# Convolution taps of two of eight heads: from TensorE's projection to GpSimd

## What was changed

Positions 6 and 7 of the visiting order (heads 3 and 7) are `APART`: TensorE projects them with the plain weight (3 matmuls instead of 12 for q or k). ScalarE copies the projection into `raw`, with the last three columns of the previous batch kept in front, and writes the newest tap into `kq` by two copies with a scale per channel. For each of the three older taps GpSimd multiplies `raw`, shifted, by the tap into `tapped` and adds `tapped` to `kq`. ScalarE then applies silu in place ("curve"), and GpSimd squares as before. From batch 2 on these positions come first in a batch (`VISIT`) and count half in the planned times; in batches 0 and 1 they stay behind the other heads. Their weight preparation has one tap instead of four, the two heads' tap loads to all partitions fall away, and four small loads of taps (`tap_of`) come in.

```diff
+APART = (6, 7)
+VISIT = (6, 7, 0, 1, 2, 3, 4, 5, 8)
...
     "proj": {"act": 1.6, "pool": 2.6},
+    "curve": {"pool": 0.8},
...
+    def apart(t, b, pos):
+
+        for j in range(TAPS - 2, -1, -1):
+            put(t + 1.6 + 1.0 * (TAPS - 2 - j), "conv", b, (pos, j))
+        put(t + 5.0, "curve", b, pos)
+
     def project(b, at):
 
-        for pos in range(NSTEP):
-            put(at(pos), "begin", b, pos)
-            put((at(pos) + at(pos + 1)) / 2, "proj", b, pos)
-            if pos % 2:
-                put(at(pos + 1) + 2.5, "norm2", b, pos // 2)
+        for k, pos in enumerate(VISIT):
+            put(at(k), "begin", b, pos)
+            put((at(k) + at(k + 1)) / 2, "proj", b, pos)
+            if pos in APART:
+                apart((at(k) + at(k + 1)) / 2, b, pos)
+                if pos % 2:
+                    put(at(k + 1) + 7.0, "norm2", b, pos // 2)
+            elif pos % 2:
+                put(at(k + 1) + 2.5, "norm2", b, pos // 2)
...
+        cost = [0.0]
+        for pos in VISIT:
+            cost.append(cost[-1] + (0.5 if pos in APART else 1.0))
+        return lambda k: t + span * cost[k] / cost[-1]
...
+    first = START + 8.0
     for p in range(NSTEP // 2):
         for b in range(2):
             for k in range(2):
-                t = START + 3.4 * (4 * p + 2 * b + k)
-                put(t, "begin", b, 2 * p + k)
-                put(t + 1.6, "proj", b, 2 * p + k)
-            put(t + 6.5, "norm2", b, p)
+                pos = 2 * p + k
+                if pos in APART:
+                    t = first + 40.8 + 1.4 * (2 * b + k)
+                    put(t, "begin", b, pos)
+                    put(t + 0.7, "proj", b, pos)
+                    apart(t + 0.7 + 2.4 * b, b, pos)
+                else:
+                    t = first + 3.4 * (4 * p + 2 * b + k)
+                    put(t, "begin", b, pos)
+                    put(t + 1.6, "proj", b, pos)
+            put(START + 57.5 + 5.0 * b if pos in APART else t + 6.5, "norm2", b, p)
...
             def squares(b, pos):
                 if pos == NSTEP - 1:
                     return
-                pool.wait_ge(silu_done, proj_use[b, pos] + 1)
+                if pos in APART:
+                    pool.wait_ge(conv_done, conv_use[b, pos] + 1)
+                else:
+                    pool.wait_ge(silu_done, proj_use[b, pos] + 1)
...
+            def conv(b, at):
+
+                pos, j = at
+                k = APART.index(pos)
+                pool.wait_ge(silu_done, proj_use[b, pos] + 1)
+                n = n_tapped[0]
+                n_tapped[0] += 1
+                if n > 0:
+                    pool.wait_ge(added_done, n)
+                nc.gpsimd.tensor_tensor(tapped[:, :, :], raw[:, k, :, j:j + BT],
+                                        tap_of[:, 2 * k:2 * k + 2, j:j + 1].to_broadcast([P, 2, BT]), ALU.mult
+                                        ).then_inc(tapped_done, 1)
+                pool.wait_ge(tapped_done, n + 1)
+                kept = batch_of(b, HEADS[pos])
+                nc.gpsimd.tensor_tensor(kept, kept, tapped[:, :, :].rearrange("p w (n t) -> p n w t", t=C), ALU.add
+                                        ).then_inc(added_done, 1)
...
+                if pos in APART:
+                    k = APART.index(pos)
+                    if b == 0:
+                        act.wait_ge(consts, 2)
+                    else:
+                        act.wait_ge(added_done, adds_of[b - 1, pos])
+                        nc.scalar.activation(raw[:, k, :, 0:TAPS - 1], raw[:, k, :, BT:BT + TAPS - 1], ACT.Copy
+                                             ).then_inc(old_done, 1)
+                        act.wait_ge(old_done, conv_use[b, pos] + 1 - len(APART))
+                    nc.scalar.activation(raw[:, k, :, TAPS - 1:], proj_bank[n % 2][:, :].rearrange("p (w t) -> p w t", w=2),
+                                         ACT.Copy)
+                    for slot in range(2):
+                        last = nc.scalar.activation(batch_of(b, HEADS[pos])[:, :, slot, :], ps[:, :, slot, :], ACT.Copy,
+                                                    scale=tap_of[:, 2 * k + slot, TAPS - 1:TAPS])
+                    last.then_inc(silu_done, 1)
+                    return
                 nc.scalar.activation(batch_of(b, HEADS[pos]), ps, ACT.Silu, scale=1 / W_SCALE).then_inc(silu_done, 1)
+
+            def curve(b, pos):
+
+                act.wait_ge(added_done, adds_of[b, pos])
+                kept = batch_of(b, HEADS[pos])
+                nc.scalar.activation(kept, kept, ACT.Silu, scale=1 / W_SCALE).then_inc(conv_done, 1)
...
             def taps_of(b, pos, slot):
-                for j in range(TAPS):
+                dst = proj_bank[proj_use[b, pos] % 2][:, slot * BT:(slot + 1) * BT]
+                js = range(TAPS - 1, TAPS) if pos in APART else range(TAPS)
+                for j in js:
                     for n, (w_part, x_part) in enumerate(PARTS):
-                        last = mm(proj_bank[proj_use[b, pos] % 2][:, slot * BT:(slot + 1) * BT],
-                                  w_taps[:, 2 * pos + slot, w_part, j, :], x16[:, x_part, b * BT + j:(b + 1) * BT + j],
-                                  start=(j == 0 and n == 0), stop=(j == TAPS - 1 and n == len(PARTS) - 1))
+                        w = weight(pos, slot, w_part)
+                        last = mm(dst, w if pos in APART else w[:, j * P:(j + 1) * P],
+                                  x16[:, x_part, b * BT + j:(b + 1) * BT + j],
+                                  start=(j == js[0] and n == 0), stop=(j == TAPS - 1 and n == len(PARTS) - 1))
```

More of the change, by code:

```diff
@@ L62 @@
 NSTEP = len(HEADS) + 1
+APART = (6, 7)
+VISIT = (6, 7, 0, 1, 2, 3, 4, 5, 8)
+WHOLE = tuple(pos for pos in range(NSTEP) if pos not in APART)
 LN_EXP = "natural_log_exp_and_others"
@@ L115, in steady @@
     def steady(t, span):
-        return lambda pos: t + span * pos / NSTEP
+        cost = [0.0]
+        for pos in VISIT:
+            cost.append(cost[-1] + (0.5 if pos in APART else 1.0))
+        return lambda k: t + span * cost[k] / cost[-1]
     def relate(t, s, j):
@@ L167, in order @@
     cross(START + 125.0, 0, 0)
-    project(3, lambda pos: START + 102.0 + 4.0 * pos if pos < 6 else -9.0 + 18.0 * (pos - 6))
+    project(3, lambda k: START + 102.0 + 4.0 * k if k < 6 else -9.0 + 18.0 * (k - 6))
     for s in range(groups):
@@ L236, in post_ln_block @@
     on_pe = program(steps, "pe")
-    ring_use, proj_use, pair_use, logs_before = {}, {}, {}, {}
+    ring_use, proj_use, conv_use, adds_of, pair_use, logs_before = {}, {}, {}, {}, {}, {}
     for st in on_pe:
@@ L242, in post_ln_block @@
             proj_use[s, i] = len(proj_use)
+            if i in APART:
+                conv_use[s, i] = len(conv_use)
         elif name == "norm2":
             pair_use[s, i] = len(pair_use)
-            logs_before[s, i] = s if s >= 2 else 0
+            logs_before[s, i] = s if s >= 2 or i == max(APART) // 2 else 0
         if name in ("gate", "vals", "decay", "scores", "cross1", "cross2", "keys", "turn_o", "mix", "split",
@@ L249, in post_ln_block @@
     ring_steps = list(ring_use)
+    n_adds = 0
+    for name, s, i in program(steps, "pool"):
+        if name == "conv":
+            adds_of[s, i[0]] = n_adds + 1
+            n_adds += 1
     with ExitStack() as ctx:
@@ L273, in post_ln_block @@
         later = sb("later", [P, C])
-        w_taps = sb("w_taps", [P, NP, 2, TAPS, P], F16)
+        w_taps = sb("w_taps", [P, 2 * len(WHOLE), 2, TAPS, P], F16)
+        w_plain = sb("w_plain", [P, 2 * len(APART), 2, P], F16)
+        tap_of = sb("tap_of", [P, 2 * len(APART), TAPS])
+        raw = sb("raw", [P, len(APART), 2, TAPS - 1 + BT])
+        tapped = sb("tapped", [P, 2, BT])
         wg16 = sb("wg16", [P, 2, HV], F16)
@@ L379, in post_ln_block @@
         silu_done, sq_done, n2_done = sem("silu_done"), sem("sq_done"), sem("n2_done")
+        conv_done, old_done, tapped_done, added_done = sem("conv_done"), sem("old_done"), sem("tapped_done"), sem("added_done")
         ring_done = sem("ring_done")
@@ L407, in post_ln_block @@
         NCONST = 12
-        N_SMALL, N_W, N_MLP = 12, 3, 3
+        N_SMALL, N_W, N_MLP = 12 + 2 * len(APART), 3, 3
         def side(hh):
@@ L420, in chunk_heads, with weight, kind @@
             return ap[:, c * HH:(c + 1) * HH]
+        def weight(pos, slot, part):
+            if pos in APART:
+                return w_plain[:, 2 * APART.index(pos) + slot, part, :]
+            return w_taps[:, 2 * WHOLE.index(pos) + slot, part, :, :].rearrange("p j c -> p (j c)")
+        def kind(pos, slot):
+            return 1 - slot if HEADS[pos] < HH else slot
         def batch_of(b, h):
@@ L469, in _ @@
             sp.dma_start(wo[:, :, :], Wo.rearrange("(a p) n -> p a n", p=P)).then_inc(ld_small, 16)
+            for k, pos in enumerate(APART):
+                for slot in range(2):
+                    conv = (conv_k, conv_q)[kind(pos, slot)]
```

(46 more changed lines are left out.)

## What the kernel has to compute

```python
def _causal_dw_conv_silu(x, w):              # KS = 4 taps, one filter per channel
    y = conv_general_dilated(swapaxes(x, 1, 2), w[:, None, :], window_strides=(1,),
                             padding=[(KS - 1, 0)], feature_group_count=C)
    return silu(swapaxes(y, 1, 2))

q = _causal_dw_conv_silu(x @ Wq, conv_q).reshape(bsz, seq_len, H, KD)   # H = 8, KD = 128
k = _causal_dw_conv_silu(x @ Wk, conv_k).reshape(bsz, seq_len, H, KD)
v = _causal_dw_conv_silu(x @ Wv, conv_v).reshape(bsz, seq_len, H, VD)   # VD = 32
q = _l2norm(q)
k = _l2norm(k)
# per time step
state = a4 * (state - b4 * rk) + b4 * vk
o_t = einsum('bhvk,bhk->bhv', state, q_t)
# then rms norm, gate, Wo, layer norm, three dense layers of +-1 weights, layer norm
```

## The kernel as it stood

| what | value |
|---|---|
| median of 3 runs | 665.53 us (665.42 to 670.72) |
| profiled execution: time, span | 667.77 us, 666.0 us |
| granted TensorE clock, mean | 0.944 |
| TensorE matmul busy | 598.7 us (90%) |
| VectorE, ScalarE, GpSimd busy | 348.7 us (52%), 305.8 us (46%), 151.3 us (23%) |
| TensorE busy, 170 to 300 us and 300 to 420 us | 121.37 of 130.00 us and 112.44 of 120.00 us |
| TensorE busy on the projections (L1185) | 219.03 us, from 25.9 to 479.7 us |

### One profiled run, no edit

The page is one execution under the profiler, slowest core; times in us unless marked ns, Lnnn a source line. Parts: engine busy times, 40 slices in busy tenths (PEclk is TensorE's granted clock), DMA queues, the critical chain, the costliest instruction groups (busy, mean ns, idle before and its releaser), DMA issues.

```text
span 666.0 us, 21542 instructions
## 1 busy us (share of the span) xinstructions
PE 598.7 (90%) x9350; PEld 510.1 (77%) x9350; DVE 348.7 (52%) x885; ACT 305.8 (46%) x533; POOL 151.3 (23%) x169
## 2 busy tenths in 40 slices
PE   4669999996999998999999997999989799999997
PEld 3558877885787887878788886787778587788886
DVE  0784504494254669644445687435447956435442
ACT  3343258331246644664566545555544225345343
POOL 1055735232222221113213220141221001001000
PEclk8699999998697999899899998998989979999999
DMA  5820001102000110210000102100001020000000
GB/s 176 224 65 1 3 1 18 49 2 57 10 14 10 21 39 10 52 24 2 19 11 14 45 10 44 31 2 19 10 10 49 10 57 19 10 2 10 10 10 6
DMA packets 49039, 19.58 MB, mean 29 GB/s; under 512 B 38064, under 2 KB 45488, under 8 KB 48944
## 3 DMA queue, kind: packets, MB, share of 16 engines
q1 hardware_dynamic: 48944, 18.20, 11.6%
HBM read 12.94 MB, written 5.24 MB: 27 GB/s over the span
## 4 chain that ended last, share of the span: by engine, by line
PE 66%; DVE 16%; issue 9%; ACT 3%; DMA 3%; POOL 2%; SPq 2%; DVEq 0%; POOLq 0%
PE bank L1185 18%; PE bank L1210 8%; PE bank L1375 5%; PE recur_ps L1323 5%; DVE prod L977 4%; PE bank L1220 4%; DVE unit L980 3%; PE bank L1255 3%; PE recur_ps L1311 2%; PE bank L1282 2%; PE bank L1246 2%; PE bank L1256 2%; PE recur_ps L1333 2%; PE recur_ps L1292 2%; PE recur_ps L1300 2%
## 5 line engine op out<-in xcount | busy, mean ns | idle before, releaser
L1185 PE MATMUL bank<-x,w_taps 128*128 128x256 f16 x1728 | 219.0, 282 | 9.0 <-DVE w_taps L892 5.9
L1185 PEld LDWEIGHTS bank<-x,w_taps 128*128 128x128 f16 x1728 | 165.9, 100 | 42.5 <-issue 11.1
L608 POOL TENSOR_TENSOR sq<-kq 128x512 f32<-128x512 f32 x64 | 69.0, 1078 | 284.5 <-ACT kq L707 267.0
L707 ACT ACTIVATE kq<-bank 128x512 f32<-128x512 f32 x64 | 38.2, 597 | 78.6 <-PE bank L1185 78.4
L1210 PE MATMUL bank<-x,w_taps 128*128 128x256 f16 x576 | 73.9, 275 | 0.0
L1210 PEld LDWEIGHTS bank<-x,w_taps 128*128 128x128 f16 x576 | 52.8, 98 | 7.8
L980 DVE TENSOR_TENSOR unit<-unit,prod 128x30 f32<-128x30 f32 (+14 forms) x120 | 46.6, 389 | 4.1
L999 DVE TENSOR_TENSOR keyd<-bank,dend 128x512 f32<-128x512 f32 x32 | 22.1, 690 | 44.0 <-PE bank L1282 43.8
L977 DVE TENSOR_TENSOR prod<-unit 128x30 f32<-128x30 f32 (+14 forms) x120 | 42.6, 355 | 2.1
L638 POOL TENSOR_TENSOR state_g<-state,decay_end 128x256 f32<-128x256 f32 x32 | 20.4, 637 | 101.6 <-DVE state L1028 101.6
L1100 DVE SCALAR_TENSOR_TENSOR h<-bank,h 128x512 f16<-128x512 f32 x32 | 22.0, 687 | 38.8 <-ACT h L801 33.4
(11 more groups left out here) (150 smaller groups left out, 943.3 us busy)
## 6 DMA issues: line engine op xcount, KB each, us to landing
kq<-in_L_attn_conv_k SPq DMA_DIRECT2D x8, 256.0 KB, 8.7
kq<-in_L_attn_conv_q SPq DMA_DIRECT2D x8, 256.0 KB, 9.2
scratch<-nmat SPq DMA_DIRECT2D x64, 32.0 KB, 1.7
unit<-scratch SPq DMA_DIRECT2D x4, 512.0 KB, 3.4
scratch<-unit SPq DMA_DIRECT2D x16, 128.0 KB, 2.2
umat<-scratch SPq DMA_DIRECT2D x64, 32.0 KB, 2.0
nmat<-in_L_attn_x SPq DMA_DIRECT2D x4, 256.0 KB, 3.5
xres<-in_L_attn_x SPq DMA_DIRECT2D x16, 64.0 KB, 1.9
```

Of the source, the lines that this page charges most:

```text
L608: nc.gpsimd.tensor_tensor(sq[:, pos % 2, :].rearrange("p (n t) -> p n t", t=2 * C), src, src, ALU.mult).then_inc(sq_done, 1)
L707: nc.scalar.activation(batch_of(b, HEADS[pos]), ps, ACT.Silu, scale=1 / W_SCALE).then_inc(silu_done, 1)
L1185: last = mm(proj_bank[proj_use[b, pos] % 2][:, slot * BT:(slot + 1) * BT], w_taps[:, 2 * pos + slot, w_part, j, :], x16[:, x_part, b * BT ...
```

## Forecast, written ahead of the run

The prediction took TensorE to bound the kernel while projections last (93% busy). Sum: 665.5 + 16 at the start - 27 saved + 20 of stalls = 674.5 us; predicted 674 us, range 648 to 700.

## Timing with the edit

Change in run time: +11.7%.

The changed kernel takes 745.07 us (742.93 to 748.5, 4 runs) beside 666.87 us for the kernel before on the same chip: a ratio of 1.117 with a 95% interval of 1.110 to 1.124, so 78 us slower. Times are medians; a ratio compares runs in the chip's faster state alone, so it need not be the quotient of the two medians given. The profiled execution took 748.5 us with a span of 746.4 us and a granted TensorE clock of 0.895 instead of 0.944.

The account below looks back on a forecast made before the run.

Parts of the forecast that it names:

- the right sign: Whole kernel: predicted slower, 674 us; chances 0.50 slower by over 1%, 0.17 within 1%, 0.33 faster by over 1%.
- 16 at the start: Start: GpSimd's taps, squares and weight scalings hold TensorE at the norms; +16 us after a few microseconds of slack.
- 27 saved: Six later batches: shorter projections of the two heads save 27 us of TensorE.
- 20 of stalls: Later batches: ScalarE's waits and a slowed DVE stall TensorE 3 to 4 us per batch, 20 us in all.
- TensorE bounds the kernel, 93% busy, so 288 matmuls give 36.5 us: While projections last, 170 to 420 us: TensorE 93% busy is the bound; 288 matmuls at 127 ns are 36.5 us.
- The forecast of GpSimd's chain: Start: four heads' taps, four squares and two weight scalings, 37 us from about 74.5 us, to 111 instead of 87.
- The slack that turned the 24 us of the chain into 16: Start: a few microseconds of slack were taken to reduce the delay from GpSimd's end at 111 instead of 87 to +16 us.
- a step of 1.22 us for 0.40 us of work beside a GpSimd instruction: VectorE (DVE): an instruction that met a GpSimd one took 1.22 us instead of 0.40.
- up to 10 us per batch: Later batches: twelve more GpSimd instructions slow DVE by up to 10 us per batch.
- ScalarE's wait in its own order: Later batches: ScalarE waits for each head's taps some 4 us beyond the planned gap, twice per batch; the recurrence uses ScalarE.

## Looking back

### Why the prediction was wrong: the right sign and a time 71 us too short

The main cause of the 78 us: GpSimd's 96 tap instructions are a serial chain; GpSimd's own squares and masks stand behind it, and ScalarE and TensorE wait for it in their fixed orders. With these instructions and the waits for them left out, the kernel took 666.15 us, 0.998 (0.994 to 1.003) of the kernel before; with them it took 745.07. About half of the loss lies ahead of the recurrence and half in its first 20 chunks, and TensorE's shorter work paid for none of it. The forecast was 665.5 + 16 at the start - 27 saved + 20 of stalls; measured were 39.7 at the start, no saving, and 36.8 of stalls in chunks 0 to 20. The sign came out right although the saving failed, since both losses were under-sized.

- **"TensorE bounds the kernel, 93% busy, so 288 matmuls give 36.5 us": this step failed.** With that saving alone and nothing in its place the kernel took 671.95 us, 1.005 (1.0002 to 1.009) of the one before. The projections were 29.3 us shorter; 14.0 us went into the other matmuls, which ran at a lower granted clock (0.900 for 0.944 in the profiled runs; 0.900 to 0.913 in all ten runs, 0.935 to 0.959 in the kernel before on that chip), and 17.9 us into idle time of TensorE. The prediction read a busy share as a bound. TensorE reached its waits for GpSimd, ScalarE and VectorE earlier and waited longer there (for GpSimd's squares 8.9 us in all instead of 3.8, for VectorE's transposes of the inverse 9.9 instead of 5.4), and after such a wait work ran at half the clock: 16 matmuls of the state update took 1.92 us instead of 1.08. Best of all was the saving together with the new order and without ScalarE's extra passes, 0.985 of the kernel before. Those passes, which had no term in the sum, take that back: with them and without taps it is 0.998.

- **The start: the mechanism was right, the size was not.** The forecast of GpSimd's chain, its last square done at 111 us, was met (112.7 us), and the first mask moved from 97.75 to 120.46 us. But the first solve moved by 39.7 us, not by the 16 us that were counted. Two things were wrong. The slack that turned the 24 us of the chain into 16 was not there: without the taps of batches 0 and 1 the first solve came 22.6 us earlier. And the taps of batches 2 and 3 were not counted for the start: they stand among the first group's masks and run while VectorE inverts that group, and cost 16.1 us more. They move the start of that inverse by 10.4 us (138.0 us with them alone, 127.6 without any taps) and lengthen it: from its first to its last step VectorE took 37.7 us in the change, 29.8 us without any taps and 28.7 us in the kernel before.

- **VectorE beside GpSimd: right at the start; in the later batches the two did not meet.** The prediction had a step of 1.22 us for 0.40 us of work beside a GpSimd instruction, and up to 10 us per batch from it. In the first inverse of the changed kernel 16 of the 60 steps take over 0.7 us, 5 in the kernel before. The other three inverses had no tap beside them: they ran at 286 to 321, 443 to 478 and 585 to 616 us, the taps of batches 4 to 7 at 249 to 271, 327 to 346, 406 to 429 and 484 to 503 us. They took 34.6, 34.8 and 31.2 us, no longer than before (35.4, 35.7 and 31.7), and in chunks 0 to 20 VectorE was busy for 180.9 us instead of 179.2. Timeline of VectorE in the first inverse (start, duration, instruction):

```profile
174.13 0.40 DVE L1084 TENSOR_TENSOR prod<-unit 128x240 f32<-128x240 f32 x1
174.56 1.35 DVE L1087 TENSOR_TENSOR unit<-unit,prod 128x240 f32<-128x240 f32 x1
175.95 1.15 DVE L1084 TENSOR_TENSOR prod<-unit 128x238 f32<-128x238 f32 x1
177.13 1.35 DVE L1087 TENSOR_TENSOR unit<-unit,prod 128x238 f32<-128x238 f32 x1
```

  and of GpSimd in the same stretch:

```profile
174.25 1.40 POOL L685 TENSOR_TENSOR kq<-kq,tapped 128x512 f32<-128x512 f32 x1
175.79 1.04 POOL L680 TENSOR_TENSOR tapped<-raw,tap_of 128x512 f32<-128x512 f32 x1
176.91 1.30 POOL L685 TENSOR_TENSOR kq<-kq,tapped 128x512 f32<-128x512 f32 x1
```

  Each of the three long VectorE steps ends 0.2 to 0.3 us behind the end of a GpSimd instruction that ran beside it. The Trainium skill, page "SBUF — State Buffer", section "Who interferes with whom", says that a VectorE instruction with two SBUF inputs contends with a GpSimd instruction that reads SBUF; the trace agrees (0.40 us for the step that began ahead of GpSimd's addition, 1.15 to 1.35 us for those that began behind a GpSimd instruction).

- **The later batches: stalls of 20 us were expected, against a saving of 27 us; measured were 36.8 us more and no saving.** The mechanism named, ScalarE's wait in its own order, is there, and it was under-sized: in chunks 0 to 20 the eight waits for a head's last addition took 42.0 us, 5.3 us each, not 4, since an addition takes 1.27 us and not 1.08, and a head's three taps 7.6 us and not 6.6 (2.52 us from one tap to the next). Behind that wait stands the copy of `z` that the recurrence needs: TensorE waited up to 12.4 us for it, 27.2 us in four waits, one in each of batches 4 to 7. With ScalarE's second pass, the squares and TensorE's norms of these heads planned some 15 us later, and all of GpSimd's work kept, chunks 0 to 20 took 339.3 us instead of 367.5, and the kernel 718.88 us. Only ScalarE's part is not enough: when ScalarE alone no longer waited, the kernel took 727.8 us, and in chunks 0 to 20 TensorE waited 20.1 us instead of 8.6 for the squares, which stand behind the taps in GpSimd's order.

- **What is left open.** With the later order in batches 4 to 7, chunks 0 to 20 still take 8.5 us longer than before. VectorE is busy for 188.1 us in them, 9.0 more than before, and no run here shows that this is the cause. Nor do the runs tell why 4.4 us are lost behind chunk 20; the profiled run without any taps, the longest of its ten, lost 6.2 us there, nearly all in the steps into chunks 26 and 27 as in the change, so the taps are not needed for it.

### What to carry to other kernels

A busy share of 93% is not a bound: before work is moved off an engine, take that work away alone, and see whether the time moves. Work put on an idle engine costs little by its own time and much by where its consumers stand: in fixed orders, every instruction that waits for it holds up all that is behind it, and freeing one engine only hands the wait to the next one that needs the result. Place the consumer as far behind as the chain is long (here some 15 us, the length of the two heads' chain, took back 28.2 of 36.8 us), and do not lay such a chain where the kernel has nothing else to do, as at its start.

### What the runs showed of the hardware that was not expected

With less work on TensorE its clock fell, and half of the saving went with it: with 288 matmuls fewer and nothing else changed, the granted clock in the profiled run fell from 0.944 to 0.900 (0.900 to 0.913 in all ten runs, 0.935 to 0.959 before), and the remaining matmuls took 14.0 us more for 29.3 us less of projections. In one stretch of 11.6 us in which TensorE waited 2.20 us for GpSimd the clock was 0.58, most of it at the half level, 1.2 GHz for 2.4 GHz; the kernel before waited 0.60 us there and had 1.00. The fall came while TensorE was still busy, 0.7 us ahead of that wait, and the full level returned 7.3 us behind its end; the same 16 matmuls took 1.92 us for 1.08 us. The Trainium skill, page "TensorE: Matmul & The Clock Gate", section "HAM oscillation — how this bites in real kernels", describes matmul loops that fall to the lower clock in the waits between their pieces; this trace agrees that work behind a wait ran at the lower clock, but here the fall did not come in the wait.

An addition in place on GpSimd took 1.27 us where a multiplication of the same 128x512 elements into another tile took 1.06 us. The operation is not what differs: in the kernel before, a multiplication in place (`gate`) took 1.27 us and an addition into another tile (`dec`) 1.05 us.

```profile
L630 POOL TENSOR_TENSOR dec<-cneg,later 128x512 f32<-128x512 f32 x16 | 16.7, 1046 | 41.4 <-DVE cneg L931 41.4
L614 POOL TENSOR_TENSOR gate<-gate,onw 128x512 f32<-128x512 f32 x8 | 10.2, 1270 | 37.6 <-ACT gate L713 37.6
```
